# Expert rows that carry their residual, mean, inverse deviation and node number

## The chip, the cores and the metric

One core of one Trainium2 chip runs the whole program in one launch. The time is device microseconds from start to end, the median of several runs. For the kernel before it is 2255.58 us, over three runs between 2253.83 and 2261.09.

## The reference

A layer of a graph network is followed by a mixture of experts. There are 3125 nodes of 256 words and 53125 edges.

```python
edge_index_t = jnp.stack([src, dst], axis=1)
x = x + _L0_gnn_ref(_layernorm(x, axis=-1), edge_attr_256, edge_index_t, ...)
x = x + _L0_ffn_ref(_layernorm(x, axis=-1)[None], ...)[0]
```

The first line of work gathers a node row for each edge and each direction, builds messages from it and the edge, sums them by node, divides by the count, applies a leaky ReLU, adds the normalised row and normalises again with gamma and beta. The second, which the change is about, is this for each normalised row:

```python
logits = xf @ router_w.T + router_b
idx = jnp.argmax(logits, axis=-1)
h = jax.nn.relu(jnp.einsum('nd,ndh->nh', xf, w1t) + jnp.take(b1, idx, axis=0))
out = jax.nn.relu(jnp.einsum('nh,nhd->nd', h, w2t) + jnp.take(b2, idx, axis=0))
```

Each row goes to one of 32 experts, with a hidden width of 64. The result is added to the row as it was before its normalisation, which is called the residual row here.

## The kernel before

The program is written engine by engine (SP, POOL, ScalarE, VectorE, TensorE); each engine's instructions run in the order in which they are written, and semaphores tie the engines together. Five stages follow one another.

1. A prologue normalises the node rows, writes them to HBM (h_rows), and ranks and tables the edges.
2. Two message passes over 440 tiles of up to 128 edges each. For each tile POOL gathers 128 node rows by an index column (L491). In the first pass it also scatters 128 rows of 258 words to rows_by_src, by an index column, with a bounds check that drops rows whose index is out of range (L500). Rows are turned into sums by one-hot products on TensorE (L1227, L1228), and VectorE adds them to the arena in SBUF (L946). During the first pass, once the weights have been turned (L638), ScalarE's queue issues one DMA that fills all of rows_by_expert in HBM from w_gnn, as padding (L640).
3. The node update, in turns that work on several blocks of 128 nodes at once (25 blocks, loop and turns at L992 to L1057 on VectorE). At the end of a block, VectorE takes the inverse deviation of the updated row (L1015) and writes the normalised row behind the residual row in the arena (L1017). POOL adds beta to a block of x (L541). The router's argmax gives an expert for each row (L992 to L1000).
4. VectorE ranks the rows by expert (L1072 to L1104), so that each of 56 tiles of 128 slots belongs to one expert and unused slots are padding. POOL then scatters the 25 blocks of normalised rows to rows_by_expert (L547).
5. The expert stage and the end. SP loads four tiles at a time, 512 KB, into one of two buffers (load_rows, L409). For each tile TensorE turns the rows (rows_T, L1312), ScalarE evacuates them (L692), VectorE copies the expert's first weights next to each other (first_weights, L1132), TensorE multiplies (layer_1, L1323), ScalarE applies bias and ReLU (L698), TensorE multiplies again (layer_2, L1331), and VectorE writes the ReLU of the result into y2 (results, L1138). y2 holds four tiles; SP stores it to outputs_by_expert (L418), and the first result of the next four waits for this store (ys_out). When all 14 stores have landed, POOL gathers for each block of nodes the output rows by their slots (L557), VectorE adds the residual rows from the arena (L1156), and SP writes the block to the output (L423).

In stage 5 the program of TensorE asks for the rows of tile t + 2, then layer 1 of t + 1, then layer 2 of t; VectorE copies weights for t and then evacuates the result of t - 2. The lines that the prediction speaks of are:

```python
if t % ES == 0 and t:
    v.wait_ge(ys_out, 16 * (t // ES))
v.wait_ge(f_o, t + 1)
v.tensor_scalar(y2[:, t % ES, :], f_o_ps[t % 3], 0.0, None, ALU.max).then_inc(f_oc, 1)
```

Here ES is 4, the tiles of a group; f_o counts TensorE's results and f_oc VectorE's.

## Time and profile before

| | |
|---|---|
| median of 3 runs | 2255.58 us (2253.83 to 2261.09) |
| the profiled execution's own time | 2260.0 us |
| its span, first to last instruction | 2258.2 us |
| its mean granted TensorE clock | 0.882 |
| busy: PE, DVE, ACT, POOL | 1661.5, 1507.7, 1178.5, 1351.7 us |
| DMA | 347.70 MB, 154 GB/s over the span |

PE is TensorE, PEld its weight loads, DVE VectorE, ACT ScalarE, POOL GpSimd and SP SyncE; a q behind the name (SPq) is an engine's instruction queue, where its DMAs are issued. The profile comes from one execution, whose time lies 4.4 us above the median of the runs. In a group or a timeline, "idle" is the time in which the engine stood still just before the instruction, and the arrow names what ended that. Clock columns are shares of the full 2.4 GHz. The shares of busy time are averages over all stages; the change touches stage 5 and parts of stages 3 and 4, and there a stage's own numbers count.

### The profile page before, as it was taken

What the parts mean: (1) busy time and instruction counts of PE and PEld (TensorE: products, weight loads), DVE (VectorE), ACT (ScalarE), POOL (GpSimd) and SP (SyncE); (2) the same over time, 40 slices, a digit from 0 to 9 for tenths busy, and PEclk for the clock granted to TensorE, in tenths of its full rate; (3) what the DMA queues carried; (4) which work ended last, traced back from release to release, by engine and by line L of the source; (5) the groups of instructions that cost most, each with busy time, mean ns of one, the idle gap of its engine ahead of it and who ended that gap; (6) DMA issues with size and microseconds to landing.
All of it is one profiled execution on the core that took longest, in us unless ns stands there. A gap on an engine that the chain in (4) does not pass through costs nothing.

```text
span 2258.2 us, 38782 instructions
## 1 busy us (share of the span) xinstructions
PE 1661.5 (74%) x5334; PEld 978.2 (43%) x5334; DVE 1507.7 (67%) x3247; ACT 1178.5 (52%) x3433; POOL 1351.7 (60%) x1413
## 2 busy tenths in 40 slices
PE   4566666666666766676668999999999989882581
PEld 1233333332332333333334555555555567771571
DVE  6464666665656655565558999999999857775132
ACT  6455566656665656665566555555555433330240
POOL 3276777777777777777775777777777600002104
PEclk6689888889888888889989999999999999995795
DMA  6557555555555555555555767767667721050344
GB/s 186 183 154 254 153 155 150 153 150 156 148 156 154 151 153 154 157 152 152 156 152 156 202 197 205 203 195 205 196 200 206 178 45 33 28 100 33 120 144 136
DMA packets 297903, 347.70 MB, mean 154 GB/s; under 512 B 112179, under 2 KB 251638, under 8 KB 296593
## 3 DMA queue, kind: packets, MB, share of 16 engines
q1 hardware_dynamic: 231224, 158.05, 26.2%
...
HBM read 260.17 MB, written 87.11 MB: 154 GB/s over the span
## 4 chain that ended last, share of the span: by engine, by line
PE 30%; issue 23%; POOL 20%; DMA 14%; DVE 9%; DVEq 1%; ACT 1%; POOLq 1%; SPq 1%; ACTq 0%
PE ps L1227 16%; POOL X L491 10%; PE ps L1228 8%; POOL rows_by_src L500 7%; DMA X<-h_rows,X 3%; DMA rows_by_src<-X,slot_to 3%; DMA X<-to_table 2%; DMA outputs_by_expert<-X 2%; PE ps L1252 1%; POOL rows_by_expert L547 1%; POOL X L557 1%; DMA X<-rows_by_src 1%; PE ps L1323 1%; DMA arena<-in_dst_dram 1%; DVE arena L960 1%
## 5 line engine op out<-in xcount | busy, mean ns | idle before, releaser
L1227 PE MATMUL ps<-X,PROH 128*128 128x512 f32 x1760 | 1016.2, 661 | 409.6 <-DVE PROH L931 408.3
L491 POOL DMA_INDIRECT X<-h_rows,X x880 | 844.9, 960 | 351.7 <-issue 217.9
L946 DVE TENSOR_TENSOR arena<-arena,ps 128x769 f32 x880 | 835.9, 950 | 23.0 <-PE ps L1228 21.8
L612 ACT ACTIVATE PROH<-dist,ones_m 128x128 f32<-128x128 f32 x880 | 353.4, 402 | 593.5 <-PE ps L1228 561.0
L931 DVE TENSOR_TENSOR PROH<-X 128x256 f32<-128x256 f32 x880 | 378.5, 430 | 394.4 <-DMA X<-h_rows,X 292.2
L1227 PEld LDWEIGHTS ps<-X,PROH 128*128 128x128 f32 x1760 | 343.9, 208 | 549.5 <-DVE PROH L931 503.9
L1228 PEld LDWEIGHTS ps<-PROH 128*128 128x128 f32 x1760 | 359.8, 204 | 476.7 <-issue 476.7
L1228 PE MATMUL ps<-PROH 128*128 128x257 f32 x1760 | 560.6, 402 | 0.0
L500 POOL DMA_INDIRECT rows_by_src<-X,slot_to x416 | 420.8, 1012 | 141.1 <-issue 120.4
L609 ACT ACTIVATE dist<-iota_f,key_blk 128x128 f32<-128x128 f32 x440 | 176.7, 402 | 14.4
L609 ACT ACTIVATE dist<-iota_f,X 128x128 f32<-128x128 f32 x440 | 170.8, 388 | 1.1 <-DMA X<-rows_by_src 1.1
L627 ACT ACTIVATE key_blk<-key_dst,first_n 128x1 f32<-128x1 f32 x440 | 129.6, 295 | 53.9
L1252 PE MATMUL ps<-w_gnn,X 128*128 128x256 f32 x600 | 141.9, 387 | 1.6
L541 POOL TENSOR_TENSOR arena<-arena,X 128x256 f32 x25 | 17.4, 695 | 200.8 <-DMA arena<-in_x_dram 200.8
L621 ACT ACTIVATE late<-X,first_e 128x1 f32<-128x1 int32 x440 | 123.7, 281 | 25.7 <-DMA X<-to_table 18.6
L624 ACT ACTIVATE key_dst<-late,X 128x1 f32<-128x1 f32 x440 | 129.7, 295 | 14.4
L1252 PEld LDWEIGHTS ps<-w_gnn,X 128*128 128x128 f32 x600 | 111.6, 192 | 17.5 <-issue 3.3
L557 POOL DMA_INDIRECT X<-outputs_by_expert,rows x25 | 25.2, 1010 | 120.8 <-DMA outputs_by_expert<-X 113.5
L1138 DVE TENSOR_SCALAR X<-ps 128x256 f32<-128x256 f32 x56 | 23.7, 423 | 103.3 <-PE ps L1331 61.7
L692 ACT ACTIVATE X<-ps 128x256 f32<-128x256 f32 x56 | 21.4, 383 | 87.9 <-PE ps L1312 87.9
L919 DVE SCALAR_TENSOR_TENSOR outside<-key_blk 128x2 f32<-128x2 f32 x220 | 34.4, 156 | 41.4 <-ACT key_blk L627 31.0
L547 POOL DMA_INDIRECT rows_by_expert<-arena,rows x25 | 25.8, 1031 | 50.8 <-DVEq L1105 43.5
...
## 6 DMA issues: line engine op xcount, KB each, us to landing
X<-rows_by_src SPq DMA_DIRECT2D x440, 129.0 KB
X<-in_edge_attr_dram SPq DMA_DIRECT2D x440, 128.0 KB
...
X<-to_table SPq DMA_DIRECT2D x440, 3.0 KB
rows_by_src<-X,slot_to POOLq DMA_INDIRECT x416, 2.7
```

Source lines behind the costliest of these rows:

```text
L491: g.indirect_dma_start(out=Xv[:, u, at_:at_ + D], out_offset=None, in_=table_rows[:, :], in_offset=bass.IndirectOffsetOnAxis(ap=Xi[:, u, 2 ...
L500: g.indirect_dma_start(out=from_dram[:, :], out_offset=bass.IndirectOffsetOnAxis(ap=slot_to[:, u:u + 1], axis=0), in_=Xv[:, u, D:D + SENT] ...
L609: a.activation(dist[:, (u % 2) * P:(u % 2 + 1) * P], iota_f[:, :], ACT.Square, bias=key).then_inc(dist_ready, 1)
L612: a.activation(OHv[:, u % RING, :], dist[:, (u % 2) * P:(u % 2 + 1) * P], ACT.Relu, scale=-1.0, bias=ones_m[:, 0:1]).then_inc(oh_ready, 1)
L621: a.activation(late[:, w:w + 1], Xi[:, u, 2 * D + EDGE:2 * D + EDGE + 1], ACT.Relu, scale=-1.0, bias=first_e[:, bass.ds(n, 1)]).then_inc(l ...
L624: a.activation(key_dst[:, w:w + 1], late[:, w:w + 1], ACT.Identity, scale=4096.0, bias=Xv[:, u, 2 * D + NDST:2 * D + NDST + 1]).then_inc(k ...
L627: a.activation(key_blk[:, u:u + 1], key_dst[:, w:w + 1], ACT.Identity, bias=first_n[:, bass.ds(n, 1)]).then_inc(key_done, 1)
L931: v.tensor_tensor(PRv[:, u % RING, 0:D], Xv[:, u, 0:D], Xv[:, u, D:2 * D], ALU.mult).then_inc(prod_ready, 1)
L946: v.tensor_tensor(sums, sums, ps[u % RING][:, 0:SW], ALU.add).then_inc(summed, 1)
L1227: nc.tensor.matmul(acc[:, 0:512], OHv[:, u % RING, :], Xv[:, u, 0:2 * D], start=True, stop=True)
L1228: nc.tensor.matmul(acc[:, 512:SW], OHv[:, u % RING, :], PRv[:, u % RING, :], start=True, stop=True).then_inc(mm_done, 1)
L1252: last = nc.tensor.matmul(ps[2][:, 0:D], ST[:, d, kk, :], w_gnn[:, (d * 6 + kk) * D:(d * 6 + kk + 1) * D], start=(d == 0 and kk == 0), sto ...
```

## The change

Rows of rows_by_expert grow from 256 to 259 words (XR). They now hold the residual row, its mean, its inverse deviation and its node number instead of the normalised row. The node update leaves these columns behind the residual row: the reciprocal is written there directly, a copy of one column takes the mean there, and the normalised row, still wanted by the router, moves to word 260 (XN_AT). POOL writes the node numbers with one iota when the last block is done. Padding is a row of zeros whose node number, 1 << 20, is out of range; it is filled in from a row that POOL sets in the prologue, and SP waits for the fill before it loads the router's rows over that row.

In the expert stage there are four buffers of four tiles for the rows (xt2, in the part of the arena whose sums are no longer needed). VectorE normalises a tile into xn2, a new instruction, three tiles ahead (rows_scaled), and TensorE turns that. VectorE's result instruction adds the residual row to the ReLU and writes one of eight slots (yg). POOL scatters each finished tile straight to the output by the node numbers, with a bounds check that drops the padding. SP reloads a buffer when the four scatters that used it have landed. The store to outputs_by_expert, the gathers, the additions and the block writes are gone.

```diff
@@ -36,6 +36,9 @@
 W_LEN = 2 * NH + D
 GROUPS_X = FT // ES
 YG = 8
+XR = D + 3
+XB = 4
+XN_AT = D + 4
 NONE = -1048576.0
 FULL = E // P
 MAIN = -(-E // P)
@@ -64,8 +67,7 @@
         h_dram = dram("h_rows", (N, D))
         to_dram = dram("to_table", (SLOTS + E, 6), I32)
         from_dram = dram("rows_by_src", (SLOTS, SENT))
-        xs_dram = dram("rows_by_expert", (FT * P, D))
-        ys_dram = dram("outputs_by_expert", (FT * P, D))
+        xs_dram = dram("rows_by_expert", (FT * P, XR))
 
...
 
-        xt2 = [X[:, i * ES * D:(i + 1) * ES * D].rearrange("p (s w) -> p s w", s=ES) for i in range(2)]
-        xT2, y2 = (X[:, i * ES * D:(i + 1) * ES * D].rearrange("p (s w) -> p s w", s=ES) for i in (2, 3))
+        xt2 = [arena[:, i * ES * XR:(i + 1) * ES * XR].rearrange("p (s w) -> p s w", s=ES) for i in range(XB)]
+        xn2 = arena[:, XB * ES * XR:XB * ES * XR + ES * D].rearrange("p (s w) -> p s w", s=ES)
+        assert XB * ES * XR + ES * D <= FROM_AT and XN_AT + D <= SW
+        xT2 = X[:, YG * D:(YG + ES) * D].rearrange("p (s w) -> p s w", s=ES)
         w1s = PROH[:, 0:ES * 3 * NH].rearrange("p (s w) -> p s w", s=ES)
         hT2 = PROH[:, ES * 3 * NH:ES * (3 * NH + P)].rearrange("p (s w) -> p s w", s=ES)
         yg = X[:, 0:YG * D].rearrange("p (s w) -> p s w", s=YG)
         b1T = rows[0:NH, 360:360 + NX]
+        pad_row = rows[:, 0:XR]
+        node_id = S0[:, :, XR - 1].bitcast(I32)
 
         ps = [ctx.enter_context(nc.psum_tensor(f"ps{i}", [P, 1024], F32)) for i in range(4)]
...
@@ -404,25 +410,16 @@
 
             sp.wait_ge(xs_out, 16 * NBLK)
             def load_rows(k):
-                if k >= 2:
-                    sp.wait_ge(f_xT, ES * (k - 1))
-                sp.dma_start(xt2[k % 2], xs_dram[k * ES * P:(k + 1) * ES * P, :].rearrange("(s p) d -> p s d", p=P)
-                             ).then_inc(xt_in[k % 2], 16)
-
-            load_rows(0)
-            load_rows(1)
+                if k >= XB:
+                    for t in range((k - XB) * ES, (k - XB + 1) * ES):
+                        sp.wait_ge(out_done[t % YG], 16 * (t // YG + 1))
+                sp.dma_start(xt2[k % XB], xs_dram[k * ES * P:(k + 1) * ES * P, :].rearrange("(s p) d -> p s d", p=P)
+                             ).then_inc(xt_in[k % XB], 16)
+
             for k in range(GROUPS_X):
-                if k + 2 < GROUPS_X:
-                    load_rows(k + 2)
-                sp.wait_ge(f_oc, ES * (k + 1))
-                sp.dma_start(ys_dram[k * ES * P:(k + 1) * ES * P, :].rearrange("(s p) d -> p s d", p=P), y2
-                             ).then_inc(ys_out, 16)
-            for b in range(NBLK):
-                n = P if b < NBLK - 1 else TAIL
-                sp.wait_ge(out_ready, b + 1)
-                sp.dma_start(out[b * P:b * P + n, :], yg[0:n, b % YG, :]).then_inc(out_done[b % YG], 16)
+                load_rows(k)
             for s in range(YG):
-                sp.wait_ge(out_done[s], 16 * len(range(s, NBLK, YG)))
+                sp.wait_ge(out_done[s], 16 * len(range(s, FT, YG)))
 
         @block.gpsimd
...
@@ -460,6 +457,8 @@
             g.wait_ge(past_ready, 1)
             for a0 in range(MEMBER_END, FROM_AT, SW):
                 g.memset(arena[:, a0:min(a0 + SW, FROM_AT)], 0.0).then_inc(zeroed, 1)
+            g.memset(pad_row[:, 0:XR - 1], 0.0).then_inc(pad_ready, 1)
+            g.memset(pad_row[:, XR - 1:XR].bitcast(I32), 1 << 20).then_inc(pad_ready, 1)
 
             g.wait_ge(flag_known, 1)
...
@@ -540,23 +539,24 @@
                 g.wait_ge(hx_in, 32 * b1_)
                 g.tensor_tensor(xb, xb, be_r, ALU.add).then_inc(xb_ready, 1)
 
+            g.wait_ge(block_done, NBLK)
+            g.iota(node_id, pattern=[[P, NBLK]], base=0, channel_multiplier=1).then_inc(ids_ready, 1)
+            g.wait_ge(ids_ready, 1)
             g.wait_ge(xs_init, 16)
             g.wait_ge(slots_x_ready, 1)
             for b in range(NBLK):
                 n = P if b < NBLK - 1 else TAIL
                 g.indirect_dma_start(
                     out=xs_dram[:, :], out_offset=bass.IndirectOffsetOnAxis(ap=slot_xi[0:n, b:b + 1], axis=0),
-                    in_=S0[0:n, b, D:2 * D], in_offset=None).then_inc(xs_out, 16)
+                    in_=S0[0:n, b, 0:XR], in_offset=None).then_inc(xs_out, 16)
             g.nop().then_inc(all_sent, 1)
 
-            g.wait_ge(ys_out, 16 * GROUPS_X)
-            for b in range(NBLK):
-                n = P if b < NBLK - 1 else TAIL
-                if b >= YG:
-                    g.wait_ge(out_done[b % YG], 16 * (b // YG))
+            for t in range(FT):
+                g.wait_ge(f_oc, t + 1)
                 g.indirect_dma_start(
-                    out=yg[0:n, b % YG, :], out_offset=None, in_=ys_dram[:, :],
-                    in_offset=bass.IndirectOffsetOnAxis(ap=slot_xi[0:n, b:b + 1], axis=0)).then_inc(y_in[b % YG], 16)
+                    out=out[:, :], out_offset=bass.IndirectOffsetOnAxis(
+                        ap=xt2[t // ES % XB][:, t % ES, XR - 1:XR].bitcast(I32), axis=0),
+                    in_=yg[:, t % YG, :], in_offset=None, bounds_check=N - 1, oob_is_err=False).then_inc(out_done[t % YG], 16)
 
         @block.scalar
...
@@ -636,9 +636,9 @@
             for i in range(6):
                 a.wait_ge(wt_ready, i + 1)
                 a.activation(w_gnn[:, i * 2 * D:(i + 1) * 2 * D], banks[i % 4], ACT.Copy).then_inc(wt_read, 1)
-            a.wait_ge(wt_read, 6)
-            a.dma_start(xs_dram.rearrange("(p g a) w -> p g (a w)", p=P, a=8),
-                        w_gnn[:, 0:8 * D].rearrange("p (g w) -> p g w", g=1).broadcast_to([P, FT // 8, 8 * D])
+            a.wait_ge(pad_ready, 2)
+            a.dma_start(xs_dram.rearrange("(p g) w -> p g w", p=P),
+                        pad_row.rearrange("p (g w) -> p g w", g=1).broadcast_to([P, FT, XR])
                         ).then_inc(xs_init, 16)
             with a.Fori(W_GROUP, GROUPS) as k:
...
@@ -1012,9 +1012,11 @@
                     b = i - 3
                     b1_ = b + 1 if isinstance(b, int) else v.snap(b + 1)
                     v.wait_ge(x1_std, b1_)
-                    v.reciprocal(sm(17, 1), sm(2, 1)).then_inc(x1_rstd, 1)
+                    v.reciprocal(col(arena, b * SW + D + 1), sm(2, 1)).then_inc(x1_rstd, 1)
+                    v.tensor_copy(col(arena, b * SW + D), sm(12, 1))
                     v.wait_ge(x1_rstd, b1_)
-                    v.tensor_scalar(col(arena, b * SW + D, D), col(arena, b * SW, D), sm(12, 1), sm(17, 1),
+                    v.tensor_scalar(col(arena, b * SW + XN_AT, D), col(arena, b * SW, D), sm(12, 1),
+                                    col(arena, b * SW + D + 1),
                                     ALU.subtract, ALU.mult).then_inc(block_done, 1)
                 if has(i, 2):
...
@@ -1126,19 +1128,35 @@
             done(v.memset(hT2[NH:NH + 1, :, :], 1.0))
             v.nop().then_inc(tiles_known, 1)
 
+            def rows_scaled(t):
+                if t % ES == 0:
+                    k = t // ES
+                    v.wait_ge(xt_in[k % XB], 16 * (k // XB + 1))
+                if t >= ES:
+                    v.wait_ge(f_xT, t - ES + 1)
+                r = xt2[t // ES % XB][:, t % ES, :]
+                v.tensor_scalar(xn2[:, t % ES, :], r[:, 0:D], r[:, D:D + 1], r[:, D + 1:D + 2],
+                                ALU.subtract, ALU.mult).then_inc(f_xn, 1)
+
             def first_weights(t, at_t):
                 if t >= ES:
                     v.wait_ge(f_h, t - ES + 1)
                 v.tensor_copy(w1s[:, t % ES, :], arena[:, bass.ds(at_t, 3 * NH)]).then_inc(f_w1, 1)
 
             def results(t):
-                if t % ES == 0 and t:
-                    v.wait_ge(ys_out, 16 * (t // ES))
+                if t >= YG:
+                    v.wait_ge(out_done[t % YG], 16 * (t // YG))
                 v.wait_ge(f_o, t + 1)
-                v.tensor_scalar(y2[:, t % ES, :], f_o_ps[t % 3], 0.0, None, ALU.max).then_inc(f_oc, 1)
-
+                v.scalar_tensor_tensor(yg[:, t % YG, :], f_o_ps[t % 3], 0.0, xt2[t // ES % XB][:, t % ES, 0:D],
+                                       ALU.max, ALU.add).then_inc(f_oc, 1)
+
+            rows_scaled(0)
+            rows_scaled(1)
+            rows_scaled(2)
             v.wait_ge(ffw_in, 16 * 9)
             for t in range(FT + 2):
+                if t + 3 < FT:
+                    rows_scaled(t + 3)
                 if t < FT:
                     if t % ES == 0:
                         _, at_ = nc.values_load_multi_w_load_instructions(
@@ -1148,12 +1166,6 @@
                     first_weights(t, at_[2 * (t % ES)])
                 if t >= 2:
                     results(t - 2)
-
-            for b in range(NBLK):
-                n = P if b < NBLK - 1 else TAIL
-                v.wait_ge(y_in[b % YG], 16 * (b // YG + 1))
-                y = yg[0:n, b % YG, :]
-                v.tensor_tensor(y, y, S0[0:n, b, 0:D], ALU.add).then_inc(out_ready, 1)
 
         @block.tensor
...
@@ -1303,14 +1315,12 @@
             pe.wait_ge(ffw_in, 16 * 9)
 
             def rows_T(t):
-                if t % ES == 0:
-                    k = t // ES
-                    pe.wait_ge(xt_in[k % 2], 16 * (k // 2 + 1))
+                pe.wait_ge(f_xn, t + 1)
                 if t >= 3:
                     pe.wait_ge(f_xTc, t - 2)
                 for kk in range(2):
                     last = nc.tensor.matmul(f_xT_ps[t % 3][:, kk * P:(kk + 1) * P],
-                                            xt2[t // ES % 2][:, t % ES, kk * P:(kk + 1) * P], ident[:, :],
+                                            xn2[:, t % ES, kk * P:(kk + 1) * P], ident[:, :],
                                             start=True, stop=True)
                 last.then_inc(f_xT, 1)
```

The order of instructions moves at three places. Each piece shows an engine's instructions as they stand; ISA and REGISTER_ALU work on registers, TENSOR_LOAD reads registers from SBUF, and the brackets name the semaphores waited for.

VectorE in the expert stage, around the first result that waits for a store, before:

```order
L1138 TENSOR_SCALAR X<-ps 128x256 [waits f_o]
L1132 ISA [waits f_h]
L1132 COPY PROH<-arena 128x192
L1138 TENSOR_SCALAR X<-ps 128x256 [waits f_o,ys_out]
L1132 ISA [waits f_h]
L1132 COPY PROH<-arena 128x192
L1138 TENSOR_SCALAR X<-ps 128x256 [waits f_o]
L1144 TENSOR_LOAD rows
L1132 ISA [waits f_h]
L1132 COPY PROH<-arena 128x192
```

The same place with the change, where L1138 is the scaling, L1144 the weight copy and L1150 the result:

```order
L1144 ISA [waits f_h]
L1144 COPY PROH<-arena 128x192
L1150 SCALAR_TENSOR_TENSOR X<-ps,arena 128x256 [waits f_o]
L1138 TENSOR_SCALAR arena<-arena 128x256 [waits f_xT,xt_in3]
L1144 ISA [waits f_h]
L1144 COPY PROH<-arena 128x192
L1150 SCALAR_TENSOR_TENSOR X<-ps,arena 128x256 [waits f_o]
L1138 TENSOR_SCALAR arena<-arena 128x256 [waits f_xT]
L1144 ISA [waits f_h]
L1144 COPY PROH<-arena 128x192
L1150 SCALAR_TENSOR_TENSOR X<-ps,arena 128x256 [waits f_o,out_done0]
L1138 TENSOR_SCALAR arena<-arena 128x256 [waits f_xT]
```

A step has three instructions instead of two; the wait on ys_out is gone from the results, and a scaling waits for TensorE (f_xT), and the first of a group for its load (xt_in3). From the ninth tile on a result waits for its output slot (out_done0).

POOL behind the node update, before:

```order
L547 DMA rows_by_expert<-arena,rows 7168x256 [waits slots_x_ready,xs_init]
L547 DMA rows_by_expert<-arena,rows 7168x256 x24
L557 DMA X<-outputs_by_expert,rows 128x256 [waits ys_out]
L557 DMA X<-outputs_by_expert,rows 128x256 x7
L557 DMA X<-outputs_by_expert,rows 128x256 [waits out_done0]
L557 DMA X<-outputs_by_expert,rows 128x256 [waits out_done1]
```

And with the change:

```order
L536 REGISTER_ALU
L536 COMPARE_AND_BRANCH
L543 IOTA arena 128x25 [waits block_done]
L549 DMA rows_by_expert<-arena,rows 7168x259 [waits slots_x_ready,xs_init,ids_ready]
L549 DMA rows_by_expert<-arena,rows 7168x259 x24
L556 DMA out_dram<-X,arena 3125x256 [waits f_oc] x56
L57 UNCONDITIONAL_BRANCH
```

The gathers behind all stores (ys_out) become 56 scatters, each of which waits for its own result (f_oc), and the iota stands ahead of the 25 scatters.

VectorE at the end of a block in the node update, before:

```order
L1008 REGISTER_ALU
L1009 COPY X<-ps 128x768 [waits sT_ready1]
L1014 REGISTER_ALU
L1015 RECIPROCAL small<-small 128x1 [waits x1_std]
L1017 ISA [waits x1_rstd]
L1017 REGISTER_ALU
L1017 TENSOR_SCALAR arena<-arena,small 128x256
```

And with the change:

```order
L1009 COPY X<-ps 128x768 [waits sT_ready1]
L1014 REGISTER_ALU
L1015 ISA [waits x1_std]
L1015 RECIPROCAL arena<-small 128x1
L1016 ISA
L1016 COPY arena<-small 128x1
L1018 ISA [waits x1_rstd]
L1018 TENSOR_SCALAR arena<-arena,small 128x256
```

The reciprocal and the new copy (L1016) write to an address in a register, so that a register instruction stands ahead of each, and the copy stands between the reciprocal and the instruction that waits for it.

## Rows read from the trace of the kernel before

**Rows 1.** Busy time by stage: us, engine busy (instructions), TensorE clock, DMA share, GB/s

```profile
2069.20:2106.30 37.10, 4.49 (x12) 3.41 (x12) 5.84 (x13) 0.00 (x0) 25.77 (x25) 0.55 0.25 87
2110.20:2212.60 102.40, 83.45 (x560) 76.76 (x560) 32.44 (x109) 41.63 (x112) 0.00 (x0) 0.95 0.42 131
2212.60:2258.20 45.60, 0.00 (x0) 0.00 (x0) 10.64 (x26) 0.00 (x0) 25.25 (x25) 0.50 0.52 152
```

**Rows 2.** Chain that ended last, from 2106: start us, us, what

```profile
2119.43 3.21 DMA outputs_by_expert<-X
...
2132.99 4.00 DMA outputs_by_expert<-X
```

**Rows 3.** Groups by line, VectorE, 2106 to the end: count | busy, mean | idle, releasers

```profile
L1138 DVE TENSOR_SCALAR X<-ps 128x256 f32<-128x256 f32 x56 | 23.7, 423 | 103.3 <-PE ps L1331 61.7 <-DMA outputs_by_expert<-X 41.6
```

**Rows 4.** Timeline of TensorE's weight loads, expert stage: start us, us, instruction

```profile
2116.91 0.30 PEld L1331 LDWEIGHTS ps<-arena,PROH 65*128 65x128 f32 x2
...
2118.23 0.30 PEld L1331 LDWEIGHTS ps<-arena,PROH 65*128 65x128 f32 x2
...
2138.30 0.55 PEld L1331 LDWEIGHTS ps<-arena,PROH 65*128 65x128 f32 x2
...
2140.86 0.52 PEld L1331 LDWEIGHTS ps<-arena,PROH 65*128 65x128 f32 x2
```

**Rows 5.** Timeline of VectorE: first and last result of the expert stage

```profile
2115.00 0.42 DVE L1138 TENSOR_SCALAR X<-ps 128x256 f32<-128x256 f32 x1 [38.51 <-PE ps L1331]
...
2212.18 0.42 DVE L1138 TENSOR_SCALAR X<-ps 128x256 f32<-128x256 f32 x1 [0.48 <-PE ps L1331]
```

**Rows 6.** Scatters from POOL: L500 by line, its landing, timeline; page's group of L547

```profile
L500 POOL DMA_INDIRECT rows_by_src<-X,slot_to x416: 983/1017/1215, 96.9 to 1182.1; - x139
...
DMA to landing us min/median/max: 2.3/2.7/7.9
...
1180.81 0.98 POOL L500 DMA_INDIRECT rows_by_src<-X,slot_to  x1 [0.30 <-issue]
...
L547 POOL DMA_INDIRECT rows_by_expert<-arena,rows x25 | 25.8, 1031 | 50.8 <-DVEq L1105 43.5
```

**Rows 7.** Instructions by line: duration ns min/median/max, first and last start us, forms

```profile
L1017 DVE TENSOR_SCALAR arena<-arena,small x25: 411/415/593, 1848.1 to 2042.0; - x19, 128x256 f32<-128x256 f32 x6
...
L1132 DVE COPY PROH<-arena x56: 249/251/387, 2075.8 to 2209.8; 128x192 f32 x56
...
L1005 DVE SCALAR_TENSOR_TENSOR X<-X,arena,ps x25: 475/481/482, 1833.0 to 2032.5; 128x256 f32<-128x256 f32 x25
...
L1047 DVE SCALAR_TENSOR_TENSOR X<-X x25: 424/426/894, 1835.1 to 2035.7; 128x256 f32<-128x256 f32 x25
```

**Rows 8.** The loads of rows_by_expert, L409, by line

```profile
L409 SPq DMA_DIRECT2D X<-rows_by_expert x14: 359/360/508, 2106.3 to 2194.5; - x14
...
DMA to landing us min/median/max: 3.5/3.9/4.9
```

**Rows 9.** Timeline of VectorE in the node update

```profile
1931.19 0.15 DVE L1015 RECIPROCAL small<-small 128x1 f32<-128x1 f32 x1
...
1931.61 0.41 DVE L1017 TENSOR_SCALAR arena<-arena,small  x1 [0.26 <-DVE small L1015]
...
1934.67 0.78 DVE L1047 SCALAR_TENSOR_TENSOR X<-X 128x256 f32<-128x256 f32 x1
...
1939.94 0.15 DVE L1015 RECIPROCAL small<-small 128x1 f32<-128x1 f32 x1
```

**Rows 10.** Busy time during the fill of rows_by_expert (columns as in rows 1)

```profile
182.00:206.00 24.00, 13.72 (x31) 6.73 (x32) 11.93 (x28) 14.31 (x45) 13.49 (x13) 0.86 0.97 376
```

**Rows 11.** Timeline of POOL in the node update

```profile
1934.54 0.64 POOL L541 TENSOR_TENSOR arena<-arena,X 128x256 f32 x1 [8.11 <-DMA arena<-in_x_dram]
```

**Rows 12.** Timeline of POOL and VectorE at the scatter to rows_by_expert

```profile
2075.47 0.96 POOL L547 DMA_INDIRECT rows_by_expert<-arena,rows  x1 [0.30 <-issue]
...
2075.75 0.73 DVE L1132 COPY PROH<-arena 128x192 f32 x3 [0.89 <-DVE PROH L1126]
```

12 lines of the change are left out of this document (6 added, 6 removed).

## The prediction, made before the changed kernel was run

> **What bounds the kernel now.** I read the table by stage first, for the change touches only what follows the message passes, and two small things ahead of it. After slots are known, 25 scatters to rows_by_expert fill 37 us (POOL busy 25.8), 56 expert tiles take 102.4, and a last stretch of 45.6 us has neither matmul nor activation in it: POOL gathers, VectorE adds, SP writes [rows 1]. Next the chain that ended last: in the expert stage it passes 14 times through the write of outputs_by_expert (the first of them 3.21 us, the third 4.00), then through the 25 gathers [rows 2]. Then what VectorE's result instruction waits for: 61.7 us on TensorE, which is its work, but 41.6 on that write, since one buffer of four tiles must be stored before it is filled again [rows 3]. Last, what the stage costs without this wait: TensorE starts layer 2 of one tile 1.32 us after that of the tile before (2116.91 to 2118.23) [rows 4], while first to last result took 2212.18 - 2115.00 = 97.18 us, 1.77 a step over 55 steps [rows 5]. So the stage is bound by its store, and the end by a round trip through HBM.
>
> **The sum**, against the profiled execution's own 2260.0 us (its span is 2258.2).
>
> *The last stretch goes.* From the end of the last result (2212.18 + 0.42 [rows 5]) to the end of the span are 45.6 us. In its place stands one scatter. The message pass issues the same form (128 rows out of SBUF by an index column, with a bounds check): 2.7 us from issue to landing, 2.3 to 7.9 [rows 6]. With the gap of 0.3 that stands ahead of each emission, 3.0: **-42.6**.
>
> *The store wait goes.* Eight output slots take the place of four, each freed by its own scatter. Slot t is wanted again eight tiles later, 10.6 us at 1.32; the scatter has landed after 2.7, at most 7.9. TensorE's order stays, and I take 1.34 a step for VectorE's register load every fourth tile: 55 x 1.34 = 73.7 for 97.2: **-23.5**. The 41.6 us of waiting do not all come back, as TensorE ran ahead during part of them.
>
> *What must hide in those 1.34 us.* VectorE: the scaling is the form of L1017 (0.415), the weight copy 0.251, the result with its residual the form of L1005 (0.481) [rows 7]: 1.15, and some 0.1 for the register load. It fits, with 0.1 to spare; if it doesn't, 0.1 a tile is +5.5. POOL: emission 0.98 and a gap of 0.30, so 1.28 a scatter back to back [rows 6]. It keeps up, barely; if all took the longest, 1.215 + 0.30, the step were 1.52 and the price 55 x 0.18 = +10. I take 0 for both.
>
> *Reloading.* Four buffers of four tiles; group k may be loaded only when the four scatters of group k - 4 have landed. From the result of its last tile, 4k - 13, to the scaling of tile 4k VectorE goes through eight steps, 10.7 us. Needed: up to 1.3 for POOL's turn, 2.7 to land, 0.4 for SP's issue, 3.9 for the load [rows 8], 8.3 in all. It is hidden with 2.4 to spare. Rows of 1,036 bytes in place of 1,024 add 1%.
>
> *The start of the stage.* TensorE now needs scaled rows: four scalings and a weight copy, 4 x 0.415 + 0.251 = 1.9, follow the first landing; before, rows went to TensorE at once, but its first layer-1 product waited for two transposes and an evacuation as well. **+0.4**, between 0 and 1.9.
>
> *The node update* (a turn a block, ahead of all this) gets a copy of one column on VectorE, and register operations for two columns at an address in the arena. VectorE paces these turns: 1931.19 to 1939.94, 8.75 us. The new copy stands where VectorE idles 0.26 us for its reciprocal; a one-column instruction takes 0.15 [rows 9]. I take 0.1 a turn, 25 times: **+2.5**; 0 if the gap covers it, 7.5 at 0.3 a turn if it covers nothing (twice 0.15: the copy and as much in register work).
>
> *The scatter to rows_by_expert* has the same 25 emissions; 1,031 ns mean for 1,024 bytes, against a median of 1,017 for rows of 1,032 in the message pass [rows 6]. **+0.5**, 0 to 1.5. The node numbers are written by POOL while it idles for the slots, and its two pad fills in the prologue while it waits for the tables: 0.
>
> *The pad fill of rows_by_expert* stays one DMA on the ACT queue during the first message pass, but in 7,168 pieces of 1 KB in place of 896 of 8 KB. Before, it filled 182 to 206 with the DMA engines at 0.97, and POOL got 13 emissions into these 24 us, which hold 18 at 1.28; part of that was the pause for turning the weights [rows 10]. Smaller pieces let other queues in sooner; eight times as many may hold them up for longer. I take 0; -4 if it disturbs nothing, +20 if the whole 24 us becomes a stall.
>
> Sum: -42.6 - 23.5 + 0.4 + 2.5 + 0.5 = -62.7, so 2197.3 by the profiled execution. That one is 4.4 above the median of the runs (2255.58), which makes **2193**.
>
> **Rivals.**
>
> *The scatter and VectorE exclude each other at SBUF.* For: in the node update, while POOL ran a two-operand addition from 1934.54 for 0.64, VectorE's L1047, 0.426 by its median, took 0.78 [rows 7, 9, 11]. Against: beside one emission VectorE ran three weight copies in 0.73 us, and the emission kept its 0.96 [rows 12]. All through the message pass POOL emits at 1.28 beside VectorE. If both single-source instructions held up every emission, a step were 1.28 + 0.25 + 0.41 = 1.94, the stage 55 x 0.6 = 33 us longer: 2226. The Trainium skill's page "SBUF — State Buffer", section "SBUF: two separate sides", says that it must be so: a fp32 copy from SBUF to SBUF on VectorE locks GpSimd out of the port with which it writes the descriptors of its own DMAs, and the DMA appears blocked. The sum by that rule is this 2226; by the row of three copies it is 2193. I follow the row, though three copies are few. Chance 0.10.
>
> *The reload takes the place of the store wait.* With the slowest landing seen (7.9) and the slowest load (4.9) the round is 1.3 + 7.9 + 0.4 + 4.9 = 14.5, 3.8 over its 10.7, ten times: +38, 2231. Against it: the medians leave 2.4 us, and the 512 KB stores, which shared the DMA engines with the loads, are gone. Chance 0.04.
>
> *The pad fill stalls the first pass*: POOL paces that pass, and its lists come over the same DMA engines. +20, 2213. Chance 0.10.
>
> *Slower than before.* If VectorE, held up by each emission, makes TensorE idle in every tile, its clock can fall. After the store wait of 4.0 us the granted clock was at the lower of its two levels (1.2 GHz) for a while, and layer 2 of two tiles lay 2140.86 - 2138.30 = 2.56 us apart [rows 2, 4]. Were the whole stage to stay there, with 0.2 of VectorE's lateness on top, 55 x 2.76 = 152 would stand for 73.7: +78, 2271. It decides from a step of about 2.6 us on; below that the change still wins. Against it: over the whole stage TensorE is at 0.95 of its clock [rows 1] even with 13 store waits. Chance 0.03; another 0.03 for a step so near 2.5 that the two cancel.
>
> **How the numbers follow.** The forecast, from 2185 (no price for the turns, the start and the scatter, 4 gained at the fill) to 2208 (VectorE or POOL set a step of up to 1.5, or the turns cost their most), has 0.70. To hold eight times in ten the range must reach past the pad fill (2213) and toward the port rival: 2185 to 2222. Left out are the port rival at its full price, the slow reload and the cases about or above 2248. What a measurement of this kernel can tell from no change is some 0.3%, 7 us: faster is below 2248.8, slower above 2262.3. Only the last rival gets there: faster 0.94, same 0.03, slower 0.03.
>
> **What would show it.** In the changed kernel's profile: nothing but one scatter's landing, some 3 us, after the last result; 55 steps between first and last result in 73 to 76 us, with TensorE's clock full throughout; VectorE's result waiting for TensorE alone, no out_done wait; POOL some 1.3 a scatter beside VectorE's instructions; scalings of a group's first tile not waiting for their load; turns of 8.8 to 8.9. The prediction is wrong if steps take 1.6 or more, if the scaling waits for loads every four tiles, or if POOL gets fewer than 13 emissions into the 24 us of the pad fill.

## The result, and the profile after

The changed kernel takes **2203.97 us** (median of 4 runs, 2203.0 to 2207.79), the kernel before 2256.97 (median of 4): a ratio of **0.9767, 95% interval 0.9747 to 0.9788**. That lies in the predicted range and is 11 us above the predicted time. The profiled execution is the longest of the four, 2207.79 us; its span is 2206.0.

I compare span with span, stage by stage. A stage's ends are read from the first or last row of its line in the timeline; the column of the forecast holds the terms of the sum.

| stretch | before | after | difference | forecast |
|---|---|---|---|---|
| start to the last scatter of the first pass | 1182.1 | 1190.3 | +8.2 | 0 |
| second pass, to its last gather | 624.4 | 623.7 | -0.7 | 0 |
| to the first turn of the node update | 20.4 | 21.2 | +0.8 | 0 |
| node update, to the one-hot table | 222.1 | 220.2 | -1.9 | +2.5 |
| one-hot table to the first result | 65.9 | 66.8 | +0.9 | +0.9 |
| 55 steps, first to last result | 97.2 | 72.5 | -24.7 | -23.5 |
| last result's start to the end, less its 0.42 | 45.6 | 10.8 | -34.8 | -42.6 |
| sum, with that 0.42 | 2258.2 | 2206.0 | -52.2 | -62.7 |

Three rows miss: the first pass by +8.2, the update by -4.4, the end by +7.8.

The table by stage of the changed kernel, in the columns of [rows 1], has three stretches: the scatter to rows_by_expert, the expert tiles from the first scaling on, and what follows the last result.

```profile
2075.80:2113.40 37.60, 4.69 (x12) 3.54 (x12) 5.10 (x10) 0.00 (x0) 25.95 (x25) 0.55 0.25 86
2117.20:2195.20 78.00, 76.82 (x560) 72.16 (x560) 60.69 (x168) 41.66 (x112) 52.64 (x54) 0.98 0.43 128
2195.20:2206.00 10.80, 0.00 (x0) 0.00 (x0) 0.01 (x1) 0.00 (x0) 2.64 (x3) 0.54 0.01 0
```

TensorE is busy for 76.8 of the 78.0 us and its granted clock is 0.98 of the upper level, where it had been busy for 83.5 of 102.4 at 0.95. The last stretch holds no matmul and nearly no transfer; it lasts 10.8 us where it lasted 45.6. The groups of VectorE's lines in that stage (columns as in [rows 3]), and POOL's scatter on the page:

```profile
L1138 DVE TENSOR_SCALAR arena<-arena 128x256 f32<-128x256 f32 x56 | 31.0, 558 | 36.2 <-DMA arena<-rows_by_expert 35.7 <-PE ps L1322 0.5
L1150 DVE SCALAR_TENSOR_TENSOR X<-ps,arena 128x256 f32<-128x256 f32 x56 | 23.8, 424 | 16.4 <-PE ps L1341 15.7
L1144 DVE COPY PROH<-arena 128x192 f32 x56 | 14.0, 250 | 0.4 <-PE ps L1333 0.3
```

```profile
L556 POOL DMA_INDIRECT out_dram<-X,arena x56 | 55.3, 987 | 34.1 <-DVE X L1150 18.4
```

The result L1150 waits for TensorE alone, 15.7 us in all, where the result of before had waited 41.6 for stores [rows 3]; POOL's emissions keep their length, 987 ns in the mean. The scaling L1138 waits for a load once, for the very first. But it takes 0.558 us in the mean, where I had put 0.415. The timeline shows when (start, duration, instruction, in square brackets the idle time before it):

```profile
2178.30 0.98 POOL L556 DMA_INDIRECT out_dram<-X,arena  x1 [0.34 <-issue]
2178.87 0.53 DVE L1138 TENSOR_SCALAR arena<-arena 128x256 f32<-128x256 f32 x1
2179.63 0.98 POOL L556 DMA_INDIRECT out_dram<-X,arena  x1 [0.35 <-issue]
2179.73 0.42 DVE L1150 SCALAR_TENSOR_TENSOR X<-ps,arena 128x256 f32<-128x256 f32 x1 [0.17 <-PE ps L1341]
2180.07 0.65 DVE L1138 TENSOR_SCALAR arena<-arena 128x256 f32<-128x256 f32 x1
```

A scaling that runs into the last part of an emission ends 0.1 us after it: 2180.07 + 0.65 against 2179.63 + 0.98. So do 36 of the 53 rows of L1138 in that timeline, all by 0.11 to 0.13, with 0.53 to 0.67 for their 0.40; the result from PSUM, which lies inside the emission as well, keeps its 0.42, and the emission its 0.98. The Trainium skill's page "SBUF — State Buffer", section "SBUF: two separate sides", calls the port that VectorE and GpSimd share an exclusive lock. Something exclusive shows here, but VectorE is the one that waits, by at most 0.27 us, not the emission as my rival by that rule had it; and a scaling that ends earlier within the emission keeps its 0.40.

In these steps the emission had begun before the scaling that met it, but for one scaling that still ran for 0.03 us as an emission began. What a running VectorE instruction may do to an emission shows in one place, where the scatter to rows_by_expert begins:

```profile
2075.07 1.95 DVE L1110 TENSOR_TENSOR w_gnn<-iota_f,rows 1x1736 f32<-1x1736 f32 x1 [0.15 <-DVE rows L1106]
2075.82 2.10 POOL L549 DMA_INDIRECT rows_by_expert<-arena,rows  x1 [26.81 <-DVEq L1107]
2078.22 0.99 POOL L549 DMA_INDIRECT rows_by_expert<-arena,rows  x1 [0.31 <-issue]
```

That emission takes 2.10 us for the next one's 0.99. The kernel before has the same pair at 2068.52 and 2069.23, with 2.12. As it is also the first emission of its scatter, the cause isn't shown. So the order of starts kept the rival from being tried here; the runs do not refute it.

The first and the last result, and POOL's last emission:

```profile
2122.28 0.42 DVE L1150 SCALAR_TENSOR_TENSOR X<-ps,arena 128x256 f32<-128x256 f32 x1 [1.91 <-PE ps L1341]
...
2194.78 0.42 DVE L1150 SCALAR_TENSOR_TENSOR X<-ps,arena 128x256 f32<-128x256 f32 x1 [0.46 <-PE ps L1341]
...
2197.47 0.98 POOL L556 DMA_INDIRECT out_dram<-X,arena  x1 [0.30 <-issue]
```

The steps take 72.50 / 55 = 1.318 us. POOL begins a scatter 0.8 us after its result's end (1.1 at most) through tile 42, 1.5 to 1.7 after for tiles 43 to 53, and 2.27 at the last (2197.47 - 2195.20). It stood still once, for 0.88 us, where the tiles begin that hold no rows (hardly a byte moves after 2182); back to back, at 1.29 a scatter, it wins back only 0.2 us by tile 53, and the last two results come 0.9 us apart. Why it stood still, no run shows. What the rest of the end is shows only among the queues' own instructions (POOLq is GpSimd's sequencer, and DRAIN is the closing row of an engine's queue; count, duration in ns, start). After, and then before:

```profile
L57 POOLq DRAIN  x1: 9946/9946/9946, 2195.8 to 2195.8; - x1
L57 DVEq DRAIN  x1: 439/439/439, 2194.8 to 2194.8; - x1
L57 SPq DRAIN  x1: 13/13/13, 2199.8 to 2199.8; - x1
```

```profile
L54 POOLq DRAIN  x1: 14049/14049/14049, 2243.0 to 2243.0; - x1
L54 SPq DRAIN  x1: 13/13/13, 2258.0 to 2258.0; - x1
```

GpSimd's closing drain ends at 2205.7, **7.3 us after its last emission's end** (2198.45), while VectorE's takes 0.44. SyncE, which waits for the landings of the output, was done at 2199.8. Before, GpSimd's drain ended at 2257.1, 8.7 after the last gather's emission (2246.78 + 1.57), but SyncE, waiting for the last write to the output, was done only at 2258.0: the drain was there and hidden.

The pad fill, as the page's list of DMA issues has it (last number: us to landing), and the 48 us after its issue by windows (columns as in [rows 1]):

```profile
rows_by_expert<-rows ACTq DMA_DIRECT2D x1, 7252.0 KB, 49.0
```

```profile
182.00:206.00 24.00, 14.80 (x32) 7.91 (x32) 11.92 (x28) 13.42 (x42) 12.06 (x12) 0.79 1.03 232
206.00:230.00 24.00, 10.95 (x26) 5.17 (x25) 9.91 (x25) 13.06 (x40) 13.80 (x14) 0.79 1.09 274
```

It lands after 49.0 us, with a DMA share of 1.03 to 1.09 (printed so by the profile) and at 232 to 274 GB/s, where 24 us at 376 GB/s did before [rows 10]. POOL gets 12 emissions into the first window and 14 into the second, of 18 each could hold.

In the node update, VectorE's groups over the 25 turns (after; then the row of before that answers to the first):

```profile
L1031 DVE SCALAR_TENSOR_TENSOR arena<-arena,small (+1 forms) x25 | 12.5, 502 | 4.9 <-DVE arena L1028 4.3
L1016 DVE COPY arena<-small 128x1 f32 (+1 forms) x25 | 3.3, 133 | 0.0
```

```profile
L1029 DVE SCALAR_TENSOR_TENSOR arena<-arena,small (+1 forms) x25 | 12.2, 487 | 7.3 <-DVE arena L1026 6.7
```

The copies L1016 are busy for 3.3 us, and the idle time before the normalising of the residual, four instructions later, falls from 7.3 to 4.9. VectorE's busy time in the stage is the same, 159.7 in both.

### The profile page after: what moved, and what is told of

The parts are those of the page before. It is cut to its first block, busy times and chain, and to the rows that moved or that the text cites. A ratio compares the mean times of both kernels' runs of the same rounds, so it can differ in the third digit from the quotient of the medians.

```text
span 2206.0 us, 39017 instructions
## 1 busy us (share of the span) xinstructions
PE 1657.4 (75%) x5334; PEld 974.9 (44%) x5334; DVE 1522.3 (69%) x3303; ACT 1178.9 (53%) x3433; POOL 1385.9 (63%) x1447
## 4 chain that ended last, share of the span: by engine, by line
PE 32%; issue 23%; POOL 21%; DMA 10%; DVE 9%; ACT 1%; DVEq 1%; POOLq 1%; SPq 1%; ACTq 0%
PE ps L1239 16%; POOL X L490 11%; PE ps L1240 8%; POOL rows_by_src L499 8%; DMA X<-h_rows,X 3%; DMA rows_by_src<-X,slot_to 2%; DMA X<-to_table 2%; PE ps L1264 1%; PE ps L1322 1%; PE ps L1333 1%; POOL rows_by_expert L549 1%; PE ps L1341 1%; DVE X L1009 1%; DMA arena<-in_dst_dram 1%; DVE arena L960 1%
## 5 line engine op out<-in xcount | busy, mean ns | idle before, releaser
L946 DVE TENSOR_TENSOR arena<-arena,ps 128x769 f32 x880 | 835.4, 949 | 27.1 <-PE ps L1240 25.6
L556 POOL DMA_INDIRECT out_dram<-X,arena x56 | 55.3, 987 | 34.1 <-DVE X L1150 18.4
L925 DVE CUSTOM_DVE_ANT_0 slot_to<-X,away 128x4 uint16<-128x4 uint16 x220 | 35.4, 161 | 30.0 <-DVE away L922 0.2
L1138 DVE TENSOR_SCALAR arena<-arena 128x256 f32<-128x256 f32 x56 | 31.0, 558 | 36.2 <-DMA arena<-rows_by_expert 35.7
```

Of the source, the lines that this page charges most:

```text
L946: v.tensor_tensor(sums, sums, ps[u % RING][:, 0:SW], ALU.add).then_inc(summed, 1)
```

## Experiments

The theory after this reading: the fill's pieces cost the first pass some 8 us, GpSimd's drain and lag cost the end 7.8, the store wait is gone as forecast, and VectorE's contention with the emissions is hidden by TensorE. A, B and C are the theories of the expectation above each result. Each edit is shown by its main lines. Each ratio is to the kernel before on the same chip, whose median was 2256.1 to 2261.3 by chip.

**before_fill_1k.** The kernel before, with

```diff
-            a.dma_start(xs_dram.rearrange("(p g a) w -> p g (a w)", p=P, a=8),
-                        w_gnn[:, 0:8 * D].rearrange("p (g w) -> p g w", g=1).broadcast_to([P, FT // 8, 8 * D])
+            a.dma_start(xs_dram.rearrange("(p g) w -> p g w", p=P),
+                        w_gnn[:, 0:D].rearrange("p (g w) -> p g w", g=1).broadcast_to([P, FT, D])
```

> The kernel before with one thing of the change: the pad fill in 7,168 pieces of 1,024 bytes where it had 896 of 8,192 bytes. Theory A (the fill's small pieces cost the first pass its delay): the fill lands 45 to 50 us after its issue, where it took about 24, the last scatter of the first pass starts 7 to 9 us later, and the whole is 7 to 9 us longer than the kernel before (ratio 1.003 to 1.004). Rival B (the transfers have slack and the 8 us by which the changed kernel's first pass ends later come from elsewhere): the fill is longer but the time is within 2 us of the kernel before.

```profile
rows_by_expert<-w_gnn ACTq DMA_DIRECT2D x1, 7168.0 KB, 29.3
```

Ratio 1.0002 (0.9993 to 1.0011). Theory A fell: eight times the pieces cost 5 us of landing (24.2 for the large pieces, in before_copy's trace) and nothing of the time that the measurement can tell. From the fill's issue to the pass's last scatter are 1001.2 us, 1000.2 before, 1008.2 in the changed kernel. This stretch is steady: 999.5 to 1000.3 in the three kernels with the fill of before, 1007.0 to 1008.4 in the five with the changed one. So it is not the number of pieces. What is left of the difference is 12 bytes a row and another source in SBUF; the next run keeps that source.

**after_rows_1280.** The changed kernel with rows of 320 words, each beginning at a multiple of 256 bytes:

```diff
-XR = D + 3
+XR = D + 64
+ID_AT = D + 2
```

> The changed kernel with rows of 320 words (1,280 bytes, of which 259 words are used) in the table of rows by expert, so that each piece of the fill is longer and begins at a multiple of 256 bytes. Theory A (pieces of 1,036 bytes are slow because they begin and end off the boundaries; before_fill_1k's 7,168 pieces of 1,024 bytes took 29.3 us, these 49.0): although it moves 24% more bytes, the fill lands after 30 to 38 us, the first pass ends 4 to 7 us earlier than in the changed kernel, and the whole is 3 to 7 us shorter, about 2199 us, ratio 0.974 to 0.976. Rival B (bytes and their number set it, or the source row in one partition): 55 to 61 us, first pass 3 us or more later, 2207 us or more.

```profile
rows_by_expert<-rows ACTq DMA_DIRECT2D x1, 8960.0 KB, 35.1
```

A: 24% more bytes land in 35.1 us instead of 49.0. The last scatter of the first pass starts at 1183.5 instead of 1190.3; counted from the fill's issue, 1003.2 us instead of 1008.2, so 5 of the 8 us come back. The ratio is 0.9756 (0.9743 to 0.9770). The time alone can't be told from the changed kernel's; the longer rows cost 1.7 us ahead of the first result. The Trainium skill's page "DMA: Bandwidth & Descriptors", section "How a descriptor splits into AXI transactions", says that a transaction starts at a multiple of 256 bytes, and that what lies before a descriptor's start, fetched and not used, costs time as well. It speaks of reading; here it is the written rows that begin off such a multiple. An estimate by that rule, carried over to writing, gives rows of 1,036 bytes about 37 beats of 32 bytes for the 32 of 1,024, 15% more; the traces agree in direction, but show 49.0 for 29.3, 67% more. For 1,280 bytes it gives 25% more, and 35.1 is 20%. Whether the odd start or the odd length of a row does it, these runs don't tell apart.

**after_fill_4k.** Four pad rows side by side, and so pieces of 4,144 bytes.

```diff
-        pad_row = rows[:, 0:XR]
+        pad_row = rows[:, 0:4 * XR].rearrange("p (a w) -> p a w", a=4)
```

> The changed kernel with the pad row four times side by side, so that the fill goes in 1,792 pieces of 4,144 bytes; nothing else differs. Theory A (piece size sets how long the fill takes, and its length delays the first pass): it lands after 24 to 30 us instead of 49.0, the first pass ends 5 to 8 us earlier, and the whole is 5 to 8 us shorter than the changed kernel: about 2197 us, ratio to the kernel before 0.973 to 0.974. Rival B (no effect of the piece size): 2204, ratio 0.977.

```profile
rows_by_expert<-rows ACTq DMA_DIRECT2D x1, 7252.0 KB, 25.0
```

A, in size too: 25.0 us, last scatter at 1183.6 (1002.6 us after the fill's issue), 2200.31 us, ratio 0.9727 (0.9712 to 0.9743). So the long fill, whatever makes it long, is what delayed the first pass by most of the 8 us; larger pieces shorten it as well as aligned ones. Against the kernel before, 2.4 us of the stretch are left, and no run shows their cause.

**after_fill_pass2.** The unchanged fill of 7,168 pieces, moved on ScalarE's queue from the first pass to the start of the second.

```diff
             with a.Fori(W_GROUP, GROUPS) as k:
                 keyed(k)
+            a.wait_ge(pad_ready, 2)
+            a.dma_start(xs_dram.rearrange("(p g) w -> p g w", p=P),
+                        pad_row.rearrange("p (g w) -> p g w", g=1).broadcast_to([P, FT, XR])
+                        ).then_inc(xs_init, 16)
             with a.Fori(GROUPS, 2 * GROUPS) as k:
```

> The changed kernel with the same fill of 7,168 pieces issued by ScalarE at the start of the second pass over the edges instead of inside the first one. Theory A (the fill costs only where the stage waits for the transfers; the second pass is bound by TensorE for most of its length): the first pass ends 8 us earlier or more, as nothing is filled in it, and the second pass gives back 0 to 4 us of it: 2192 to 2200 us, ratio 0.971 to 0.975. Rival B (the second pass's gathers pay the same delay): about 2204 us, ratio 0.977, with the delay moved to 1190 to 1250 us.

My theory failed here: 2222.75 us, ratio 0.9827 (0.9810 to 0.9843), **slower than the changed kernel**. The first pass did end 11.2 us earlier (1179.1; 8.5 to 9.8 against the other kernels with the long fill), but the second took 650.6 us instead of 623.7. The fill is issued at 1223.59 and takes 50.6 us. Two windows of the changed kernel, without a fill there, and the same two with it:

```profile
1223.00:1250.00 27.00, 22.01 (x59) 11.82 (x60) 21.48 (x42) 17.03 (x52) 12.84 (x14) 0.94 0.49 138
1250.00:1275.00 25.00, 25.00 (x79) 14.77 (x78) 24.06 (x40) 13.27 (x39) 17.75 (x19) 1.00 0.68 199
```

```profile
1223.00:1250.00 27.00, 16.17 (x38) 8.44 (x38) 13.78 (x25) 8.61 (x24) 9.56 (x11) 0.83 1.07 258
1250.00:1275.00 25.00, 13.42 (x34) 6.95 (x33) 10.69 (x17) 6.63 (x18) 8.00 (x9) 0.78 1.00 217
```

TensorE's busy time falls from 47.0 to 29.6 us of 52. I had called the second pass bound by TensorE and so robust; but its loads and gathers hold the DMA engines at 0.69 in its steady part, where the first pass leaves them at 0.54, and TensorE had no work laid up for 50 us. That shows the price of the long fill there; a short one was not tried in that stage.

**after_fill_update.** The pad rows (two side by side) in a part of SBUF that is free in the node update, and the fill issued there; SyncE's wait for the fill ahead of the router's rows goes:

```diff
             g.wait_ge(rows_in, 16 * 6)
             g.nop().then_inc(xb_ready, 1)
+            g.memset(pad_row[:, :, 0:XR - 1], 0.0).then_inc(pad_ready, 1)
+            g.memset(pad_row[:, :, XR - 1].bitcast(I32), 1 << 20).then_inc(pad_ready, 1)
...
             for i in range(DEPTH):
                 turn(i)
+            a.wait_ge(pad_ready, 2)
+            a.dma_start(xs_dram.rearrange("(p g a) w -> p g (a w)", p=P, a=2),
+                        X[:, 3328:3328 + 2 * XR].rearrange("p (g w) -> p g w", g=1).broadcast_to([P, FT // 2, 2 * XR])
+                        ).then_inc(xs_init, 16)
             with a.Fori(DEPTH, NBLK) as i:
```

> The changed kernel with the pad rows written to a free part of SBUF at the start of the node update and the fill (3,584 pieces of 2,072 bytes) issued by ScalarE in that stage, where the DMA engines have the least to do (0.3 to 0.5 of a slice or less), instead of in the first pass. after_fill_pass2 showed that the place matters more than I had thought: without a fill its first pass ended 11.2 us earlier than the changed kernel's, but the same fill in the second pass cost that pass 27 us. Theory A (the fill costs where loads and gathers already fill the DMA engines, and nothing where they are idle): first pass ends at about 1179, second pass and node update as long as in the changed kernel, 2191 to 2195 us, ratio 0.970 to 0.973. Rival B (the node update's loads wait behind the fill): the update grows by 5 us or more, 2198 us or more.

2200.69 us, ratio 0.9731 (0.9716 to 0.9746). A by the stages, and by the ratio at its slow edge (the time lies above the 2191 to 2195 expected): the fill lands in 27.1 us, the update keeps its 219.9, the second pass its 621.7; the first pass ends at 1182.1, not at 1179. A short fill in the first pass (after_fill_4k) is as good within the measurement.

**before_y8.** The kernel before with `y2` of eight slots, each half with a semaphore of its own: the store wait alone is taken away.

```diff
-        xT2, y2 = (X[:, i * ES * D:(i + 1) * ES * D].rearrange("p (s w) -> p s w", s=ES) for i in (2, 3))
+        xT2 = X[:, 2 * ES * D:3 * ES * D].rearrange("p (s w) -> p s w", s=ES)
+        y2 = S0[:, 0:2 * ES, 2 * D:3 * D]
...
-                if t % ES == 0 and t:
-                    v.wait_ge(ys_out, 16 * (t // ES))
+                if t % ES == 0 and t >= 2 * ES:
+                    k = t // ES
+                    v.wait_ge(ys_out[k % 2], 16 * (k // 2))
```

> The kernel before with eight slots for the results of the expert tiles in place of four (they lie in columns of the node table that are free by then), so that a result waits for the store of the group before the last one; the stores, the gather and the last addition stay. Theory A (VectorE's wait for the store makes the step 1.77 instead of 1.33): the 55 steps from first to last result take 72 to 74 us instead of 97.2 and the whole is 23 to 25 us shorter (ratio 0.989 to 0.990). Rival B (the stores also slow TensorE or the loads, so that the wait only moves): steps of 1.5 or more, less than 15 us gained.

```profile
L1142 DVE TENSOR_SCALAR arena<-ps 128x256 f32<-128x256 f32 x56 | 23.8, 425 | 72.5 <-PE ps L1335 72.5
```

A: 2236.84 us, ratio 0.9889 (0.9870 to 0.9907), 24 us less. The result waits for TensorE alone, the 55 steps take 72.2 us (1.31) and the end its 46.0. The second term of the sum stands by itself, and TensorE's own step is what sets it.

**after_no_scatter.** The changed kernel without the 56 scatters (the output is not written).

```diff
-            for t in range(FT):
-                g.wait_ge(f_oc, t + 1)
-                g.indirect_dma_start(
...
-                    for t in range((k - XB) * ES, (k - XB + 1) * ES):
-                        sp.wait_ge(out_done[t % YG], 16 * (t // YG + 1))
+                    sp.wait_ge(f_oc, (k - XB + 1) * ES)
```

> The changed kernel without the 56 scatters of finished rows to the output (the output is not written); a reload waits for the group's results instead of for their landing. Theory A (GpSimd's emission lengthens VectorE's scaling from 0.40 to 0.65 us beside it, but TensorE's 1.33 hides that; the end costs 10.8 us because of the lagging last emission and GpSimd's drain): every scaling takes 0.40, the 55 steps still take 71 to 74 us, and from the last result's end to the end of the span there are 1 to 2 us: 2194 to 2196 us in all, 9 to 10 less. Rival B (the emission also costs the steps): the 55 steps fall to 68 us or less, 2191 or less. Rival C (the end has another cause than GpSimd's emissions): the last stretch stays above 6 us.

```profile
L1129 DVE TENSOR_SCALAR arena<-arena x56: 401/404/415, 2113.4 to 2185.2; 128x256 f32<-128x256 f32 x56
```

A in all three points: every scaling takes 0.40, the steps take 72.4 us (72.5 with the scatters), and 0.46 us follow the last result; 2195.38 us, ratio 0.9727 (0.9713 to 0.9740). The end costs 10.3 us because GpSimd scatters, and the contention with VectorE costs nothing.

**after_pool_waits.** GpSimd waits for the landings itself, behind its last scatter.

```diff
+            for s in range(YG):
+                g.wait_ge(out_done[s], 16 * len(range(s, FT, YG)))
```

> The changed kernel with GpSimd itself waiting for the landing of its last scatters before its part of the program ends (SyncE waits for the same already). In the changed kernel GpSimd's closing drain ends 7.4 us after the end of its last emission and 6.2 after that emission's landing. Theory A (the drain ends a fixed time after the last emission, or waits for the queue's own work): the end does not move, within 1 us of the changed kernel. Rival B (the drain takes a fixed time from when it can begin): the end moves to 3 to 6 us later. Rival C (the drain only waits for the transfers, and is short once they have landed): the end comes 5 to 6 us earlier.

```profile
L57 SPq DRAIN  x1: 13/13/13, 2195.4 to 2195.4; - x1
L57 POOLq DRAIN  x1: 7267/7267/7267, 2195.4 to 2195.4; - x1
```

The rows say B, with its size wrong: the drain begins at 2195.4, when the last write has landed, and then takes 7.27 us in full. So its length is not a wait for these transfers; what it does in that time stays open. As the drain could begin only 1.4 us after the emission's end (2194.02), the end moved by 1.3 (10.8 to 12.1), not by 3 to 6; the time itself (2206.16 us, 0.9772, 0.9758 to 0.9785) can't tell that from nothing.

**after_xb3.** Three buffers for the loaded rows.

```diff
-XB = 4
+XB = 3
```

> The changed kernel with three buffers of four tiles for the loaded rows in place of four, so that a reload is due four tiles (5.3 us) after the landing that frees its buffer, where it had eight tiles (10.7 us). Theory A (the reload needs 8.3 us: emission 1.3, landing 2 to 3 and load 3.8 to 4, and is hidden only by the fourth buffer): 11 reloads are late by 2.5 to 3.5 us each, the stage grows by 28 to 38 us, to 2232 to 2242 us. Rival B (the reload is hidden already with three buffers): no change, 2204.

```profile
DVE arena L1138 <- DMA arena<-rows_by_expert: 61.8, 11, 35.8
```

A: 2237.37 us, ratio 0.9906 (0.9891 to 0.9921). The 55 steps take 108.0 us, 35.5 more. Besides the first load (35.8), ten reloads are late, 26.0 us together; VectorE's waits for TensorE grow as well, from 15.7 to 28.3, with TensorE's granted clock at 0.87 of the upper level over the steps. The fourth buffer is what hides the reload.

**after_no_copy.** The changed kernel without the one-column copy L1016 (the rows carry another number in the mean's place).

```diff
-                    v.tensor_copy(col(arena, b * SW + D), sm(12, 1))
```

> The changed kernel without the copy of the mean into the row (VectorE's one-column copy in the node update); the rows by expert then carry another number in the mean's place, so the expert tiles normalise with it. From the update's first copy of turned sums to the one-hot table the kernel before took 222.1 us and the changed one 220.2. Theory A (the prediction's: the copy costs 0.1 us in each of 25 turns): 2 to 3 us less, 217 to 218 us. Rival B (the copy lies in the time in which VectorE waits for its own reciprocal anyway): within 0.7 us, 219.5 to 221. The whole time can hardly tell them apart.

```profile
L1030 DVE SCALAR_TENSOR_TENSOR arena<-arena,small (+1 forms) x25 | 12.2, 487 | 7.3 <-DVE arena L1027 6.7
```

B: the update takes 219.8 us, 220.2 with the copy (2206.41 us, ratio 0.9761, 0.9748 to 0.9774); the eight other kernels here that keep the change and the copy take 219.1 to 219.9. Without it the idle time before L1030 is back at 7.3 us. So the copy costs the changed kernel nothing, but it is not what makes the update shorter than the 222.1 of before either.

**before_copy.** The kernel before with that copy alone, into a spare column.

```diff
                     v.reciprocal(sm(17, 1), sm(2, 1)).then_inc(x1_rstd, 1)
+                    v.tensor_copy(sm(17, 2)[:, 1:2], sm(12, 1))
```

> The kernel before with one thing of the change: a one-column copy on VectorE between the reciprocal and the scaling of the normalised row in each of the node update's 25 turns (it goes to a spare column). In the changed kernel VectorE's time before the instruction that normalises the residual (the second of two that follow the scaling) fell from 7.3 to 4.9 us, which paid for most of the copies' 3.3. Theory A (an instruction more in that place shortens the later gap): 0.22 us instead of 0.34 before that instruction, and an update of 219 to 221 us from the first copy of turned sums to the one-hot table, where the kernel before took 222.1. Rival B (the prediction's: 0.1 us more a turn): 224 to 225 us. Rival C (the shorter gap comes from where the reciprocal is written, not from the copy): the gap stays 0.34 and the update takes 222 to 223.

```profile
L1030 DVE SCALAR_TENSOR_TENSOR arena<-arena,small (+1 forms) x25 | 12.2, 488 | 4.9 <-DVE arena L1027 4.3
L1016 DVE COPY small<-small 128x1 f32<-128x1 f32 x25 | 3.3, 134 | 0.0
```

A: 2252.56 us, ratio **0.9985 (0.9973 to 0.9996)**. One instruction more in each turn, and the update takes 219.4 us instead of 222.1. The copies' 3.3 us are given back by the two waits behind them: the idle time before the normalising L1030 is 4.9, as in the changed kernel, for 7.3, and that before the scaling 4.0 for 5.2. So the copy is paid for, and moving the reciprocal's target is not needed for it. Two other profiles without the copy, of before_fill_1k and before_y8, take 222.0 and 223.1 us. But after_no_copy takes 219.8 without a copy, so the copy can't be the only way to the shorter update. Why a wait four instructions later gets shorter, and where the other 2 us of the 2.7 come from, no run here settles; the one instruction that POOL's addition lengthens [rows 9] takes 0.9 us less in all, as 8 of its 25 are long where 11 were.

**best_skip.** after_fill_update, with GpSimd's scatters of tiles 48 to 55 in a branch (`finished` is the scatter of one tile, `late_reg` holds the comparison):

```diff
+LATE = 48
...
+            done(v.tensor_scalar(ti[:, 2, 0:1], ex_e[0:1, NX - 1:NX], float(LATE), None, ALU.is_gt))
...
+            for t in range(LATE):
+                finished(t, out_done[t % YG])
+            with g.If(late_reg == 1):
+                for t in range(LATE, FT):
+                    finished(t, late_done_x)
+            with g.If(late_reg == 0):
+                g.nop().then_inc(late_done_x, 16 * (FT - LATE))
```

> after_fill_update, and GpSimd's scatters of tiles 48 to 55 inside a branch that is taken only when more than 48 tiles hold rows (VectorE writes the comparison beside the table of tiles); with this input they hold none, as the last tiles' scatters move no bytes. Theory A (GpSimd's drain takes 7.3 us from when GpSimd is done, and it is done 9 us earlier): from the last result's end to the end of the span 1 to 3 us instead of 10.8, 8 to 10 us less than after_fill_update: 2182 to 2187 us, ratio 0.966 to 0.969. Rival B (the drain waits for the other engines, or the branch costs as much): 10 us at the end as before.

```profile
L58 POOLq DRAIN  x1: 8402/8402/8402, 2178.6 to 2178.6; - x1
L58 DVEq DRAIN  x1: 439/439/439, 2187.1 to 2187.1; - x1
```

A on the mechanism: GpSimd's last emission ends at 2180.4, its drain at 2187.0, half a microsecond before VectorE's own (2187.1 + 0.44), and 0.24 us follow the last result. **2189.04 us, ratio 0.9684 (0.9671 to 0.9697)**, the fastest here; 2 us above what I expected, since after_fill_update was at its slow edge. With more than 48 tiles in use the branch would be taken; no run here has such an input.

## Why the prediction was right, and where its steps were not

The two large terms were right in their mechanism, and they carry the result. That the time fell as near as 11 us is in part luck: misses of +8.2 and +7.8 stand against -4.4 and -1.2, and the cause of the -4.4 is open.

- *The store wait goes*: right, -24.7 for -23.5, and shown alone by before_y8. The register load that I had allowed 0.02 a step for is not seen.
- *What must hide*: right in effect, not in its parts. VectorE needs 0.56 + 0.25 + 0.42 = 1.23 and not 1.15 of the step, since emissions hold up its scalings; after_no_scatter shows that TensorE's 1.32 covers it. The port rival had the right two engines and the wrong one waiting; the three copies that I set against it began 0.28 us after their emission did [rows 12], so they could not speak to a VectorE instruction that is there first.
- *Reloading*: right; with one buffer less each of ten reloads comes late.
- *The start of the stage and the scatter to rows_by_expert*: +0.9 for +0.9 together.
- *The last stretch goes*: the mechanism was right, the term mis-sized: -34.8 for -42.6. I replaced the 45.6 us by a gap of 0.3 and a landing of 2.7. It measured 2.27 from result to emission, 0.98 for the emission, 7.3 for GpSimd's drain and 0.25 behind it. The drain stood in the trace of before, hidden behind SyncE's last wait by less than 1 us; I read the engines' rows there, and not the queues'. The stage's end was an engine's end and not the output's.
- *The pad fill*: 0 taken, within bounds of -4 to +20, and +8.2 measured. I argued from the number of pieces, which before_fill_1k shows to be harmless; rows of 1,036 bytes made the fill last 49.0 us, where as many pieces of 1,024 lasted 29.3 and the fill of before 24.2. The sign that I had named for a wrong prediction, fewer than 13 emissions in 24 us, came: 12. So that step failed, though the time stayed in its range.
- *The node update*: +2.5 forecast, -1.9 measured. The copy costs nothing, as the lower bound of 0 had it (after_no_copy, before_copy); the gain beyond that lies outside my bounds, and its cause is open: it is there in the changed kernel with the copy and without it.
